# Scan, norm, convolution and norm in one layer instead of three

### Which function is being tuned?

```python
def _layernorm(x, axis=-1, eps=1e-05):
    m = jnp.mean(x, axis=axis, keepdims=True)
    v = jnp.var(x, axis=axis, keepdims=True)
    return (x - m) / jnp.sqrt(v + eps)
...
    params = jnp.einsum('btc,dc->btd', x, W) + b            # _L0_attn_ref
    gates, values = jnp.split(params, 2, axis=-1)
    _, hidden = jax.lax.associative_scan(_scan_op, (jax.nn.sigmoid(gates), jnp.tanh(values)), axis=1)
...
    kv = jnp.einsum('bhil,bhjl->bijhl', k_, v_)              # _L0_xattn_ref, k = v = ctx_2048
    y = jnp.fft.irfft(jnp.fft.rfft(kv, n=fft_size) * kernel_f, n=fft_size)[..., :L]
    out = jnp.einsum('bijhl,bhil->bjhl', y + kv * D[None, None, None, :, None], q_)
...
    x = _layernorm(x + _L0_attn_ref(x, L0_attn_W, L0_attn_b))
    x = _layernorm(x + _L0_xattn_ref(ctx_2048, ctx_2048, x, ssm_kernel, D, 8))
    x = _layernorm(x + _L0_ffn_ref(x, ...))
    x = _layernorm(x + _L1_attn_ref(x, ...))
    x = _layernorm(x + _L1_xattn_ref(x, ctx_2048, ...))
    x = _layernorm(x + _L1_ffn_ref(x, ...))
```

### Which lines change?

The three layers become one, with no barrier inside. The norms behind the scan and behind the convolution share one class, which works by groups of four row tiles. The Toeplitz matrix is loaded ahead of the later groups of x, and its diagonals are added ahead of all scans instead of between them. The norm of groups 2 and 3 behind the scan lies inside the first units of the convolution, which start with the first half of the batch. SyncE, not ScalarE, queues the loads of the eight raw weights, ahead of the convolution; the centring on ScalarE is cut by weights and interleaved with the norms. The constants of the routed layer are computed inside the convolution. The results of the units go through a ring of eight. The norm behind the convolution is done wholly after the last unit, in four groups; the first two are normed on ScalarE alone, the last two on both engines. The wait for the centred weights' stores stands at the end of the layer. The arithmetic of the group sums through TensorE (`sum_turned`) is replaced by the sum on GpSimd for the last group too. A line of "..." marks what is left out.

```diff
-            layer(scan_layer, conv)
-            layer(conv_layer, conv)
...
-                    layer(norm_layer, "n1", from_channels=True, ahead=routed)
...
+            layer(front_layer, routed)
...
+class RowNorm:
...
+    def group(self, tg):
+        return slice(4 * tg, 4 * tg + 4)
+    def dve_rows(self, tg):
+        return range(4 * tg, 4 * tg + 2) if tg in self.shared else range(0)
+    def act_rows(self, tg):
+        return range(4 * tg + len(self.dve_rows(tg)), 4 * tg + 4)
+    def tile(self, b):
+        return self.ps[self.pairs[b // 4][b % 4 // 2]][:, (b % 2) * C:(b % 2 + 1) * C]
+    def turn(self, pe, tg):
+        for b in range(4 * tg, 4 * tg + 4):
+            for k in range(CB):
+                mm = pe.transpose(self.tile(b)[:, k * P:(k + 1) * P], self.XT[:, k, b * S:(b + 1) * S], self.ident[:, :])
+            if b % 2:
+                mm.then_inc(self.turned, 1)
+    def statistics(self, dve, b):
+        if b % 2 == 0:
+            dve.wait_ge(self.turned, b // 2 + 1)
+        dve.bn_stats(self.row_stats[:, b, :], self.tile(b)).then_inc(self.rows, 1)
+    def moments(self, dve, b):
+        dve.wait_ge(self.rows, b + 1)
+        dve.bn_aggr(self.mean_var[:, b, :], self.row_stats[:, b, :]).then_inc(self.means, 1)
+    def deviations(self, pool, power, tg):
+        g = self.group(tg)
+        pool.wait_ge(self.means, 4 * tg + 4)
+        pool.tensor_scalar(self.spread[:, g], self.mean_var[:, g, 1], LN_EPS, None, ALU.add).then_inc(self.spreads, 1)
+        pool.wait_ge(self.spreads, tg + 1)
+        pool.tensor_tensor(self.rstd[:, g], self.spread[:, g], power[:, g], ALU.pow).then_inc(self.rstds, 1)
+    def shifted(self, dve, tg):
+        g = self.group(tg)
+        dve.wait_ge(self.rstds, tg + 1)
+        dve.scalar_tensor_tensor(self.shift[:, g], self.mean_var[:, g, 0], -1.0, self.rstd[:, g], ALU.mult, ALU.mult
+                                 ).then_inc(self.shifts, 1)
+    def normed_by_dve(self, dve, tg):
+        for b in self.dve_rows(tg):
+            dve.tensor_scalar(self.X[:, b, :], self.tile(b), self.mean_var[:, b, 0:1], self.rstd[:, b:b + 1],
+                              ALU.subtract, ALU.mult).then_inc(self.by_dve, 1)
+    def normed_by_act(self, act, tg):
+        act.wait_ge(self.shifts, tg + 1)
+        for b in self.act_rows(tg):
+            act.activation(self.X[:, b, :], self.tile(b), ACT.Identity, bias=self.shift[:, b:b + 1],
+                           scale=self.rstd[:, b:b + 1]).then_inc(self.by_act, 1)
+    def back(self, pe, tg):
+        pe.wait_ge(self.by_act, sum(len(self.act_rows(t)) for t in range(tg + 1)))
+        if tg in self.shared:
+            pe.wait_ge(self.by_dve, sum(len(self.dve_rows(t)) for t in range(tg + 1)))
+        for k in range(CB):
+            for j in range(4):
+                mm = pe.transpose(self.ps[self.pairs[tg][k]][:, j * P:(j + 1) * P],
+                                  self.X[:, tg * 4 + j, k * P:(k + 1) * P], self.ident[:, :])
+            mm.then_inc(self.backs, 1)
+    def keep_by_act(self, act, tg, ks):
+        for k in ks:
+            act.wait_ge(self.backs, CB * tg + k + 1)
+            act.activation(self.XT[:, k, tg * W512:(tg + 1) * W512], self.ps[self.pairs[tg][k]][:, :], ACT.Copy
+                           ).then_inc(self.kept, 1)
+    def keep_by_dve(self, dve, tg, k):
+        dve.wait_ge(self.backs, CB * tg + k + 1)
+        dve.tensor_copy(self.XT[:, k, tg * W512:(tg + 1) * W512], self.ps[self.pairs[tg][k]][:, :]
+                        ).then_inc(self.kept_late, 1)
+class Centring:
...
+        for w in range(2 * PAIRS):
+            cross, p = divmod(w, PAIRS)
+            sp.dma_start(self.raw[:, w, :, :], io["wcross" if cross else "wself"][2 * p:2 * p + 2, :, :].rearrange(
+                "g (k p) n -> p (g k) n", p=P)).then_inc(self.loaded[w], 16)
...
+    def weight(self, act, io, w):
...
+        for i, h in heads:
+            x = raw[:, w, i, h * D:(h + 1) * D]
+            act.activation(x, x, ACT.Identity, bias=total[:, w % 2, i, h:h + 1]).then_inc(self.shifted, 1)
+        act.wait_ge(self.shifted, len(heads) * (w + 1) + CB * min(w + 1, PAIRS))
+        act.dma_start(io["centred"][w, :, :, :], raw[:, w, :, :]).then_inc(self.stored, 16)
+def front_layer(routed, nc, io, sem, sbuf, X, XT, small, ident, ps, col, cols):
+    UNITS, RING = 2 * CH, 8
...
+        n0 = RowNorm("n0", (0, 1), ((4, 5), (6, 7), (0, 1), (4, 5)), ctx, sem, sbuf, X, XT, ps, ident)
+        n1 = RowNorm("n1", (2, 3), ((0, 1), (4, 5), (2, 3), (6, 7)), ctx, sem, sbuf, X, XT, ps, ident)
+        centring = Centring(ctx, sem, sbuf)
...
             @block.sync
             def _(sp):
                 sp.dma_start(wa[:, :, :], io["wa"].rearrange("(k p) n -> p k n", p=P)).then_inc(d_w, 16)
                 sp.dma_start(small[:, :], io["small"]).then_inc(d_small, 16)
+                sp.dma_start(tz[:, :, :], io["toep"].rearrange("h p n -> p h n")).then_inc(d_tz, 16)
                 for tg in range(1, NTG):
                     sp.dma_start(xin[:, :, tg * W512:(tg + 1) * W512],
                                  io["xT"].rearrange("(k p) n -> p k n", p=P)[:, :, tg * W512:(tg + 1) * W512]
                                  ).then_inc(d_x[tg], 16)
+                sp.dma_start(ct[:, :, :], io["ctxR"].rearrange("k p n -> p k n")).then_inc(d_ct, 16)
+                routed.load(sp, io)
+                centring.load(sp, io)
...
+                def summed(tg):
+                    pe.wait_ge(s_sum, tg + 1)
+                    n0.turn(pe, tg)
+                def convolve(n):
+                    t, (lo, hi) = tz[:, n % CH, :], conv_banks(n)
+                    pe.wait_ge(s_kv, n + 1)
+                    if n >= 2:
+                        pe.wait_ge(s_prod, 2 * (n - 1))
+                    pe.matmul(lo[:, :], t[:, 0:P], kv[:, n % 2, 0, :], start=True, stop=True)
+                    pe.matmul(hi[:, :], t[:, P:C], kv[:, n % 2, 0, :], start=True, stop=False)
+                    pe.matmul(hi[:, :], t[:, 0:P], kv[:, n % 2, 1, :], start=False, stop=True).then_inc(s_conv, 1)
+                summed(0)
                 values(2, range(1, 4))
                 values(3, range(1))
+                summed(1)
                 values(3, range(1, 4))
+                n0.back(pe, 0)
+                n0.back(pe, 1)
+                pe.wait_ge(s_act, 4 * (NTG - 1) + 2)
+                summed(2)
                 pe.wait_ge(s_act, 4 * NTG)
+                pe.wait_ge(s_diag, CH)
+                convolve(0)
+                pe.wait_ge(n0.kept, 2 * CB)
+                convolve(1)
+                for n in range(2, UNITS):
+                    if n == 2:
+                        summed(3)
+                    if n == 6:
+                        n0.back(pe, 2)
+                    if n == 11:
+                        n0.back(pe, 3)
+                    if n == 14:
+                        pe.wait_ge(n0.kept, 3 * CB)
+                        routed.products(pe, ps[0])
+                    convolve(n)
+                pe.wait_ge(s_add, HB)
+                pe.wait_ge(s_added, HB)
+                pe.wait_ge(routed.copied, 1)
+                n1.turn(pe, 0)
+                pe.wait_ge(n0.kept, 4 * CB)
+                n1.turn(pe, 1)
+                pe.wait_ge(s_add, CH)
+                pe.wait_ge(s_added, CH)
+                pe.wait_ge(s_prod, 2 * UNITS)
+                n1.turn(pe, 2)
+                n1.turn(pe, 3)
+                n1.back(pe, 0)
+                n1.back(pe, 1)
+                n1.back(pe, 2)
+                n1.back(pe, 3)
             @block.scalar
             def _(act):
                 act.dma_start(xin[:, :, 0:W512], io["xT"].rearrange("(k p) n -> p k n", p=P)[:, :, 0:W512]
                               ).then_inc(d_x[0], 16)
+                act.wait_ge(s_id, 2)
+                act.activation(early[:, :], ident[:, 0:1], ACT.Sigmoid)
...
                 act.wait_ge(d_small, 16)
                 evacuate(0, range(4))
                 evacuate(1, range(4))
                 evacuate(2, range(4))
+                n0.normed_by_act(act, 0)
+                evacuate(3, range(3))
+                n0.normed_by_act(act, 1)
+                evacuate(3, range(3, 4))
+                n0.keep_by_act(act, 0, range(CB))
+                n0.keep_by_act(act, 1, range(CB))
+                centring.folds(act, col, cols)
+                centring.weight(act, io, 0)
+                n0.normed_by_act(act, 2)
+                centring.weight(act, io, 1)
+                n0.keep_by_act(act, 2, range(CB))
+                n0.normed_by_act(act, 3)
+                centring.weight(act, io, 2)
+                n0.keep_by_act(act, 3, range(CB))
+                for w in range(3, 2 * PAIRS):
+                    centring.weight(act, io, w)
+                n1.normed_by_act(act, 0)
+                n1.normed_by_act(act, 1)
+                n1.keep_by_act(act, 0, range(CB))
+                n1.keep_by_act(act, 1, range(CB))
```

(194 more changed lines are left out.)

298 lines of the change are left out of this document (44 added, 254 removed).

### What does the profiler show before the change?

How to read it: one execution, slowest core, us unless ns; L and a number is a source line. 1 busy time by engine, 2 the same in 40 slices (tenths; PEclk the granted TensorE clock), 3 DMA queues, 4 the chain that set the end, 5 groups by cost and what they waited for, 6 DMA issues and landing times. The chain is left out here.

```text
span 1476.4 us, 27679 instructions
## 1 busy us (share of the span) xinstructions
PE 1348.9 (91%) x8297; PEld 1100.1 (75%) x8314; DVE 1074.8 (73%) x2574; ACT 934.8 (63%) x3137; POOL 868.5 (59%) x1023
## 2 busy tenths in 40 slices
PE   9897578897689999999999999999999988999992
PEld 4443466664279999999988888888888865888881
DVE  5897757898768888888887887877778857333332
ACT  2497437776658788788887777777776645222222
POOL 4585116776047677676886766756756722445543
PEclk9998769999899999999999999999999999999996
DMA  5533110000010001000011010100000165233334
GB/s 186 184 159 120 35 43 2 1 2 2 1 44 30 16 1 55 2 31 18 20 31 40 5 41 1 44 1 1 2 1 30 44 214 193 47 55 51 51 45 127
DMA packets 46084, 72.76 MB, mean 49 GB/s; under 512 B 4044, under 2 KB 32660, under 8 KB 43636
## 3 DMA queue, kind: packets, MB, share of 16 engines
q1 hardware_dynamic: 32804, 43.47, 8.8%
q0 software_dynamic: 7488, 10.23, 4.2%
q10 hardware_dynamic: 5648, 17.30, 3.0%
HBM read 50.94 MB, written 20.05 MB: 48 GB/s over the span
## 5 line engine op out<-in xcount | busy, mean ns | idle before, releaser
L1856 ACT ACTIVATE pr_<-ps,neg_ 128x128 f32<-128x128 f32 x512 | 181.3, 366 | 73.0 <-DVE neg_ L1973 72.2
L1914 POOL TENSOR_TENSOR rstd<-var,half 128x6 f32<-128x6 f32 x128 | 172.2, 1346 | 10.3 <-POOL var L1909 0.6
L1873 ACT ACTIVATE y<-ps,invsm 128x128 bf16<-128x128 f32 x512 | 145.9, 369 | 25.6 <-PE ps L1787 25.4
L1909 POOL TENSOR_TENSOR var<-stat,deps 128x6 f32<-128x6 f32 x128 | 25.6, 200 | 223.9 <-DVE stat L1953 223.9
L1925 POOL TENSOR_TENSOR z<-t,m 128x512 fp32r<-128x512 f32 x128 | 148.8, 1162 | 1.7 <-DVE t L1999 1.7
L1769 PE MATMUL ps<-qkt 128*128 128x128 f32 x1024 | 144.5, 284 | 2.3 <-ACT qkt L1848 2.1
L1769 PEld LDWEIGHTS ps<-qkt 128*128 128x128 f32 x1024 | 124.0, 191 | 29.6 <-issue 26.9
L1798 PE MATMUL ps<-phi,z 128*128 128x256 f32 x512 | 137.9, 301 | 0.7 <-POOL z L1925 0.5
L1918 POOL TENSOR_TENSOR pr_<-pr_,rec_ 128x512 f32<-128x512 f32 x128 | 133.4, 1042 | 3.4 <-DVE rec_ L1980 3.4
L1787 PE MATMUL ps<-XT 128*128 128x256 f32 x512 | 132.1, 380 | 0.6 <-ACT XT L1864 0.6
L1798 PE MATMUL ps<-plo,z 128*128 128x256 f32 x512 | 127.6, 282 | 0.0
(11 more groups left out here) (355 smaller groups left out, 3945.1 us busy)
## 6 DMA issues: line engine op xcount, KB each, us to landing
centred<-raw_weights ACTq DMA_DIRECT2D x8, 1024.0 KB, 4.0
w_low<-w_dram SPq DMA_DIRECT2D x8, 1024.0 KB, 9.6
aw_st<-centred SPq DMA_DIRECT2D x7, 1024.0 KB, 4.9
raw_weights<-wself_dram ACTq DMA_DIRECT2D x4, 1024.0 KB, 9.2
raw_weights<-wcross_dram ACTq DMA_DIRECT2D x4, 1024.0 KB, 14.5
w<-w_dram SPq DMA_DIRECT2D x2, 2048.0 KB, 20.2
aw_rows<-wproj_dram SPq DMA_DIRECT2D x7, 512.0 KB, 3.9
tz<-toep_dram SPq DMA_DIRECT2D x1, 2048.0 KB, 13.5
```

The costliest lines, as they stand in the source:

```text
L1856: ins = act.activation(pr[:, u.par, h, :], bS[:, h * S:(h + 1) * S], ACT.Exp, bias=neg[:, u.par, h:h + 1], accum_out=tot[:, u.par, h:h + 1])
L1873: ins = act.activation(y[:, u.par, h * S:(h + 1) * S], bO[:, h * S:(h + 1) * S], ACT.Copy, scale=invsm[:, head:head + 1])
L1914: pool.tensor_tensor(rstd[:, u.par, 0:6], v, half[:, :], ALU.pow).then_inc(s_rstd, 1)
```

### How fast was the old version?

| what | value |
| --- | --- |
| three timed runs | 1474.93, 1477.21, 1477.91 us, median 1477.21 us |
| the profiled execution | 1478.3 us, its span 1476.4 us |
| mean granted clock of TensorE | 0.961 of full speed |
| busy share of the span, PE / DVE / ACT / POOL | 91% / 73% / 63% / 59% |
| scan layer | from 0 to 53.2 us |
| convolution layer | from 54.3 us to 145 us |
| norm layer | from 145 us to 163.4 us |
| first matmul of the routed layer | 164.4 us |

### What happened to the run time?

Change in run time: -0.66%.

The changed kernel took 1467.55 us, median of 4 runs (1466.04 to 1468.66), against 1477.56 us for the kernel before: ratio 0.9934, 95% interval 0.9917 to 0.9951. That is 10.0 us saved, 0.45 us inside the upper bound of the range 1455 to 1468, where 16 us were forecast. The profiled execution took 1467.79 us, its span 1466.1 us, TensorE's mean granted clock 0.964. The busy shares of PE, DVE, ACT and POOL are 92%, 73%, 64% and 59%.

A forecast was written before the change was run, and what follows sets the result against it. The three layers lie on the chain to the end, VectorE setting the pace up to the convolution, PE and DVE nearly full in the units; 8.8 - 1.5 + 6.2 + 2.5 = 16 us off 1477.2 gives 1461 us, between 1455 and 1468.

The forecast's parts named there:

- The head start of the units: Before the convolution: only group 2's statistics stay between last scan and first unit, so units start near 45.5 us, 8.8 us gained.
- The price of the work put into the units: Inside the convolution's units: about 4 us inserted on each nearly full engine costs 2 to 4 us, 1.5 us net.
- The wait for the centring: Behind the units: ScalarE's centring, its weights loaded and started earlier, ends before the units, so all 6.2 us go.
- The second norm by groups: Norm behind the convolution, 18.3 us before: groups overlap better and constants leave, 2.5 us saved; its chain stays exposed.
- The strongest counter-case: Whole kernel: units start at 54 again, stretch by 8 us, second norm takes 25 us; about 1486 us; chance of slower 0.04.

### Why was the prediction right in direction and too large in size?

The main cause of the 10.0 us saved is that the wait at the end of the convolution went: before, a barrier held the next layer for 6.2 us (138.90 to 145.07 us) until the last centred weight was stored, and in the changed kernel the second norm's statistics start right behind the last add (135.62 behind 135.41 us). The units of the convolution end 3.2 us earlier and the second norm is 2.6 us shorter; 2.6 us were lost again to TensorE's clock. The main cause of the 6 us that were missing from the forecast 16 is that the units took 6.7 us longer where 1.5 were forecast. Work put into them on VectorE brought its adds into GpSimd's products, 0.73 us each instead of 0.28; undoing that for ten of the sixteen adds gave back 3.2 us.

The time lies in the forecast range by 0.45 us only. Two misses of 5.2 and 2.6 us were softened by 1.1 us more head start than forecast and by 1.0 us in later layers that nobody forecast; that much is luck.

- **The head start of the units** was forecast as 8.8 us, from the argument that only one group's statistics remain between the last scan and the first unit. It measured 9.9 us (44.41 against 54.29 us). Right, but of it only 3.2 us reached the end of the units (135.70 against 138.90 us). With the norms of groups 2 and 3 put back ahead of the second unit, that unit started 10.7 us later and the last ended only 2.4 us later, as the last 31 units took 80.5 us and not 88.8.

- **The price of the work put into the units** is the step that failed. I wrote that both engines were nearly full and that about 4 us of inserted work on each would cost 2 to 4 us, less a slow start, 1.5 us net. The units grew by 6.7 us (84.6 to 91.3). The inserted work was priced as its own time less slack. For TensorE's part that came out: with only the work inserted on VectorE left out, the units took 86.1 us, 1.5 more than before. The rest, 5.1 us, is VectorE's. There the inserted work made VectorE late, and a late VectorE reaches its add when GpSimd's next product is in flight. The add reads both operands from SBUF, ends only when that instruction has ended, and takes 0.73 us. A pair of units then takes 5.43 us instead of 5.15, VectorE is the full engine (90.9 of 92 us), and does not catch up. Some of the inserted instructions are lengthened in the same way: of the routed layer's products on VectorE, the one on 128x128 elements that runs 0.28 us in the kernel before took 1.12 us. Three runs show the effect. With the results of ten units in PSUM, so that the add has one SBUF operand, the adds took 0.28 us even under a running product, the pairs 5.15 us, and the units ended 3.2 us earlier, all inserted work still there; the kernel took 1462.1 us. With the inserted work on VectorE left out, all adds took 0.28 us and the units ended 5.1 us earlier; how the 1.9 us between these two divide over the inserted work's own time and the six adds still in SBUF is not shown. With one delay of 1.41 us put into the kernel before, twelve adds in a row went to 0.73 us and the pairs to 5.43 us, and the units took 4.2 us longer.

  A row that warned of this was there before. In the scans of the kernel before, an instruction on 128x4 elements took 2.30 us beside a GpSimd sum of 2.34 us (timeline of the kernel before):

```profile
34.43 2.34 POOL L576 TENSOR_TENSOR XT<-hid,xin 128x1024 f32<-128x1024 f32 x1
34.48 2.30 DVE L630 SCALAR_TENSOR_TENSOR a_shift<-a_mean_var,a_rstd 128x4 f32<-128x4 f32 x1 [0.87 <-POOL a_rstd L584]
```

  where the same line takes 0.16 us at its shortest. The Trainium skill ("SBUF — State Buffer", section "Who interferes with whom") states that a VectorE instruction with two SBUF inputs contends with a GpSimd instruction that reads SBUF, that whoever comes first blocks the other for the whole instruction, and that one with at most one SBUF input, outside the modes in which VectorE uses two ports for one tensor, does not contend. The trace agrees where VectorE comes second: 0.73 us with both operands in SBUF, 0.27 us with one in PSUM under a running product. That VectorE can block GpSimd in the same way was not tested in these runs.

- **The wait for the centring** was forecast to go whole, 6.2 us, and it did: the second norm's first statistics start at 135.62 us, right behind the last add at 135.41. The reason I gave, that the weights are loaded earlier, was enough but not needed. The last store is issued at 123.31 us, 12 us ahead of the last add, and such a store lands 3.9 us later (median), so that a barrier there would have found it landed (an estimate, as no run has one). But with the loads queued only behind the first unit that store was issued at 132.97 us and the kernel stayed as fast (ratio to the kernel before 0.9931, against 0.9934), and ScalarE still idled for 5.9 us ahead of its first work of the second norm. That the barrier held the time in the kernel before is shown by the delay put into it: its units ended 4.0 us later (142.91 against 138.90) and the next layer started no later. How much of the 6.2 us the barrier's removal would bring with late weights, and how much the earlier centring under a barrier, no run separates.

- **The second norm by groups** was forecast at 2.5 us and brought 2.6 us (19.3 us from its first turn to the routed layer's first matmul before, 16.7 us from the last add to that matmul after). Right in size. The better overlap of the groups and the constants moved out are not separated, and part of the gain has another source: the first 16 transposes of this norm run at 132.02 us, before the last add, where a barrier kept them behind it before.

- **A term was missing** from the sum: TensorE's clock behind the norm. Before, the last 4 us before the routed layer had a granted clock of 0.95, behind 4 us in which transposes kept TensorE busy for 3.82 us, and the layer's first 64 matmuls took 7.65 us at 1.00. In the changed kernel the turning back comes in bursts (1.97 us busy in the last 4 us before the layer), the granted clock was 0.50 from 148 to 156 us, and the same matmuls took 10.28 us: 2.6 us lost. With five dummy matmuls put into the gaps of the norm they took 7.65 us at 1.00 and the kernel took 1464.6 us, 3.3 us less by span. A granted clock of 0.50 is 1.2 GHz, one of 1.00 is 2.4 GHz. The Trainium skill ("TensorE: Matmul & The Clock Gate", section "What's actually happening") states that an idle engine falls to the lower level and that activity releases it. The trace agrees: only TensorE's activity in the norm was changed by the dummy matmuls, and the clock in front of the layer rose from 0.50 to 1.00.

In sum: 16.0 forecast, less 5.2 for the units, less 2.6 for the clock, plus 1.1 for the earlier start, makes 9.3, which is the lead in the trace where VectorE has evacuated the routed layer's first matmuls (172.60 against 163.27). The profiled span ends 10.3 us earlier; the last 1.0 us came in later layers, was not traced to a cause, and is less than the spread between executions of one kernel (1466.04 to 1468.66 us). The strongest counter-case in the prediction had the units start at 54 us, which they did not, but it had them 8 us longer, close to the 6.7 measured.

### What carries over to other kernels?

When work is moved into a loop in which two engines are both over 95% busy, price not only its own time but what a shift of phase does: here one delay of 1.4 us, put into the kernel before, brought twelve of VectorE's adds in a row onto GpSimd's products, 0.28 us more in every pair. Look in the kernel before for small VectorE instructions with two SBUF operands that take as long as a GpSimd instruction beside them, and keep one operand in PSUM where a bank is free. Transposes that come in bursts ahead of a matmul-bound stretch deserve a look at the granted clock: it cost 2.6 us here. And before expecting that a longer or shorter stretch moves the end, look at what the barrier behind it waits for: 4.2 us of longer units cost nothing where it still waited for a store.

### What did the hardware show that was not expected?

- The units have two rhythms that hold themselves. At 5.15 us a pair, in the kernel before, TensorE is the full engine and the add takes 0.28 us; at 5.43 us VectorE is full and each add meets a GpSimd product. The delay of 1.41 us moved the kernel before from the first to the second, and one operand of ten adds put into PSUM moved the changed kernel back.
- The wait for GpSimd is inside the instruction's recorded duration (0.28, 0.73 and up to 1.13 us for the same add), not in the idle time before it; the profile counts it as VectorE busy.
- Five matmuls of no use, placed in gaps of the norm, shortened the kernel by 3.3 us of span, 2.6 us of it because the 64 matmuls behind them ran at a granted clock of 1.00, where the first 8 us had 0.50 and 0.78.
